# Folding the own degrees: three gathering copies and four sums in place of sixteen copies and one sum

### What does this kernel compute?

```python
def reference(x, adj, W, b):            # x 8192 x 256, adj 8192 x 8192, f32
    m = x.mean(-1, keepdims=True)
    v = ((x - m) ** 2).mean(-1, keepdims=True)
    h = jnp.maximum((x - m) / jnp.sqrt(v + 1e-5), 0.0)
    deg = adj.sum(axis=1)
    dis = (deg + 1e-8) ** (-0.5)
    a_norm = dis[:, None] * adj * dis[None, :]
    return x + (a_norm @ h) @ W.T + b
```

### What does the change do?

The buffer `folded` gets five places for each tile and quadrant of columns. The sum over 32 columns writes the first of these. Three copies bring the sums of quadrants 1 to 3 to the partitions of quadrant 0, into places 1 to 3; the fifth keeps the constant 1e-8. Four sums over these five, one for each quadrant of `dege_own`, read partitions 0 to 31 and write the partitions of the quadrant. GpSimd waits for all four. The buffer `parts` is gone, and the fold of a part waits for the four sums of the part before.

```diff
-        folded = sb("folded", [T, BANK // QUADRANT])
-        parts = sb("parts", [T, OWN_TILES, QUADRANTS + 1])
+        folded = sb("folded", [T, QUARTER_TILES, QUADRANTS, QUADRANTS + 1])
...
                 if e:
-                    dve.wait_ge(parts_taken, e * QUADRANTS * QUADRANTS)
-                nc.vector.tensor_reduce(folded[:, 0:QUADRANTS * count],
-                                        blocks[:, 0:T * count].rearrange("p (b k) -> p b k", k=QUADRANT), AX_X, ALU.add
-                                        ).then_inc(quadrants_folded, 1)
+                    dve.wait_ge(dege_own_ready, e * QUADRANTS)
+                nc.vector.tensor_reduce(folded[:, 0:count, :, 0],
+                                        blocks[:, 0:T * count].rearrange("p (m q k) -> p m q k", q=QUADRANTS, k=QUADRANT),
+                                        AX_X, ALU.add).then_inc(quadrants_folded, 1)
                 dve.wait_ge(quadrants_folded, e + 1)
+                for of in range(1, QUADRANTS):
+                    nc.vector.tensor_copy(folded[0:QUADRANT, 0:count, :, of],
+                                          folded[of * QUADRANT:(of + 1) * QUADRANT, 0:count, :, 0]
+                                          ).then_inc(quadrants_gathered, 1)
+                dve.wait_ge(quadrants_gathered, (e + 1) * (QUADRANTS - 1))
                 for to in range(QUADRANTS):
-                    for of in range(QUADRANTS):
-                        nc.vector.tensor_copy(
-                            parts[to * QUADRANT:(to + 1) * QUADRANT, first:first + count, of],
-                            folded[of * QUADRANT:(of + 1) * QUADRANT, 0:QUADRANTS * count].rearrange(
-                                "p (m q) -> p m q", q=QUADRANTS)[:, :, to],
-                        ).then_inc(parts_taken, 1)
-                dve.wait_ge(parts_taken, (e + 1) * QUADRANTS * QUADRANTS)
-                nc.vector.tensor_reduce(dege_own[:, first:first + count], parts[:, first:first + count], AX_X, ALU.add
-                                        ).then_inc(dege_own_ready, 1)
+                    nc.vector.tensor_reduce(dege_own[to * QUADRANT:(to + 1) * QUADRANT, first:first + count],
+                                            folded[0:QUADRANT, 0:count, to, :], AX_X, ALU.add).then_inc(dege_own_ready, 1)
...
             def power_own(e):
-                pool.wait_ge(dege_own_ready, e + 1)
+                pool.wait_ge(dege_own_ready, (e + 1) * QUADRANTS)
...
-            nc.gpsimd.memset(parts[:, :, :], DEG_EPS).then_inc(fills_ready, 1)
+            nc.gpsimd.memset(folded[:, :, :, :], DEG_EPS).then_inc(fills_ready, 1)
```

More of the change, by code:

```diff
@@ L389, in build_program @@
         quadrants_folded = sem("quadrants_folded")
-        parts_taken = sem("parts_taken")
+        quadrants_gathered = sem("quadrants_gathered")
         dege_own_ready = sem("dege_own_ready")
```

### What does the profiler show before the change?

How to read it: one execution, slowest core, us unless ns; L and a number is a source line. 1 busy time by engine, 2 the same in 40 slices (tenths; PEclk the granted TensorE clock), 3 DMA queues, 4 the chain that set the end, 5 groups by cost and what they waited for, 6 DMA issues and landing times.

```text
span 693.1 us, 6436 instructions; the slowest of 8 cores (666.3 to 693.1 us)
## 1 busy us (share of the span) xinstructions
PE 522.3 (75%) x1272; PEld 260.1 (38%) x1272; DVE 357.8 (52%) x548; ACT 241.6 (35%) x370; POOL 392.3 (57%) x385
## 2 busy tenths in 40 slices
PE   0758658555525598876876684899699989999997
PEld 0423223222212243332332232344235546566886
DVE  3755554433543274453533744755376655654655
ACT  1434333222223153333332333332143334444551
POOL 2633633778998944456666686539887665100005
PEclk9999889887866699987788898899989999999999
DMA  7999999999999999999999999999999999999996
GB/s 291 427 421 427 424 424 424 421 421 422 420 420 418 424 386 415 421 422 417 426 423 423 421 409 420 366 411 419 422 378 410 407 422 380 381 416 423 425 415 239
DMA packets 41223, 282.10 MB, mean 407 GB/s; under 512 B 4576, under 2 KB 4704, under 8 KB 18912
## 3 DMA queue, kind: packets, MB, share of 16 engines
q1 hardware_dynamic: 38304, 276.45, 96.2%
q10 hardware_dynamic: 2880, 5.24, 2.1%
HBM read 279.58 MB, written 2.10 MB: 406 GB/s over the span
## 4 chain that ended last, share of the span: by engine, by line
DMA 69%; DVE 12%; PE 6%; POOL 6%; issue 3%; SPq 1%; ACT 1%; POOLq 1%; DVEq 0%; ACTq 0%
DMA row_sb<-rows 55%; DVE sums L677 8%; DMA at<-rows 6%; PE acc L543 6%; DMA at<-turned 6%; POOL at_sum L798 5%; DMA at<-x_own 3%; DVE parts L744 3%; POOL at L804 1%; POOLq L854 0%; ACT row_sb L613 0%; SPq L482 0%; DVE blocks L734 0%; DVE folded L738 0%; POOL dis_own L825 0%
## 5 line engine op out<-in xcount | busy, mean ns | idle before, releaser
L543 PE MATMUL acc<-at,xs 128*128 128x512 f32 (+1 forms) x752 | 364.2, 645 | 146.0 <-ACT xs L619 146.0
L798 POOL TENSOR_TENSOR at_sum<-at_sum,at 128x512 f32<-128x512 f32 (+1 forms) x282 | 324.6, 1151 | 136.3 <-DMA at<-turned 104.9
L677 DVE TENSOR_REDUCE sums<-row_sb 128x1 f32<-128x1368 f32 (+1 forms) x135 | 212.4, 1574 | 276.0 <-DMA row_sb<-rows 276.0
L543 PEld LDWEIGHTS acc<-at,xs 128*128 128x128 f32 x752 | 160.0, 217 | 345.5 <-issue 342.8
L613 ACT ACTIVATE row_sb<-row_sb 128x1368 f32<-128x1368 f32 (+1 forms) x135 | 180.6, 1338 | 285.4 <-DMA row_sb<-rows 285.0
L543 PE MATMUL acc<-at,hd_own 128*128 128x512 f32 (+1 forms) x280 | 106.4, 532 | 2.7 <-ACT hd_own L643 2.7
L808 POOL TENSOR_TENSOR dis<-dis,mhalf 128x1 f32<-128x1 f32 x48 | 26.4, 551 | 106.1 <-DVE dis L682 106.1
L543 PEld LDWEIGHTS acc<-at,hd_own 128*128 128x128 f32 x280 | 53.0, 190 | 55.4 <-issue 53.5
L619 ACT ACTIVATE xs<-xs,dis 128x256 f32<-128x256 f32 x44 | 22.3, 508 | 106.9 <-POOL dis L808 106.9
L702 DVE TENSOR_SCALAR xs<-xs,mv,rstd 128x256 f32<-128x256 f32 x48 | 33.4, 703 | 1.0 <-POOL rstd L814 1.0
L814 POOL TENSOR_TENSOR rstd<-vare,mhalf 128x2 f32<-128x2 f32 x24 | 17.0, 707 | 22.1 <-DVE vare L697 21.1
(11 more groups left out here) (42 smaller groups left out, 138.4 us busy)
## 6 DMA issues: line engine op xcount, KB each, us to landing
row_sb<-rows SPq DMA_DIRECT2D x90, 1368.0 KB, 12.0
row_sb<-rows SPq DMA_DIRECT2D x45, 1360.0 KB, 12.6
at<-turned SPq DMA_DIRECT2D x64, 512.0 KB, 13.9
at<-turned SPq DMA_DIRECT2D x31, 1024.0 KB, 12.9
at<-rows SPq DMA_DIRECT2D x6, 1368.0 KB, 15.0
xs<-x_others ACTq DMA_DIRECT2D x20, 256.0 KB, 7.9
at<-rows SPq DMA_DIRECT2D x2, 1360.0 KB, 15.0
hd_own<-x_own SPq DMA_DIRECT2D x4, 512.0 KB, 12.4
```

Source lines behind the costliest of these rows:

```text
L543: last = pe.matmul(acc[h][a][:, at_column:at_column + T * CHUNKS[c][5]], scaled[:, h * T:(h + 1) * T], chunk_tile(c, j), start=(k == FIRST ...
L677: nc.vector.tensor_reduce(row_sum(q), row_piece(q), AX_X, ALU.add).then_inc(dve_summed, 1)
L798: nc.gpsimd.tensor_tensor(columns, columns, chunk_tile(c, j), ALU.add).then_inc(chunk_added, 1)
```

### How fast was the old version?

| what | value |
|---|---|
| measured time, median of 3 runs | 693.87 us (693.61 to 694.84) |
| time of the profiled execution | 694.49 us |
| its span, slowest core | 693.1 us |
| spans of the four workers | 693.1, 690.4, 689.8, 689.2 us |
| spans of the idle cores | 666.3 to 666.6 us |
| busy: TensorE, VectorE, ScalarE, GpSimd | 522.3, 357.8, 241.6, 392.3 us |
| moved by DMA | 282.10 MB, mean 407 GB/s |
| shares of the span in the chain that ended last | DMA 69%, DVE 12%, PE 6%, POOL 6% |
| VectorE copies `parts<-folded` | 96, 23.7 us busy, mean 246 ns |

### What did the forecast say?

The prediction took the loads, at about 424 GB/s, to bound the kernel for most of the span. It summed 3 us from recovered loads and 1.3 us from latency to 4.3 us, giving 689.5 us, range 685.8 to 692.8.

### What happened to the run time?

Change in run time: -0.62%.

The changed kernel takes 690.03 us (median of five runs, 689.12 to 690.24), against 693.87 us for the kernel before; the ratio is 0.9938, with a 95% interval of 0.9915 to 0.996. The profiled execution took 690.12 us. Its workers' spans are 686.8, 687.9, 687.9 and 688.7 us, where they were 693.1, 690.4, 689.8 and 689.2: the worker that was slowest gained 6.3 us, the fastest 0.5.

A forecast was written before the change was run, and what follows sets the result against it.

The forecast's parts named there:

- The forecast saving of 15 us on VectorE: Own-degree folds: 17 small operations a part become 7, saving about 1.9 us, 3 to 5 beside GpSimd's additions; six parts, about 15.
- The first term of the sum, the loads: Loads held by VectorE's late piece sums while own degrees are folded: 3 us recovered of 5.7 us lost.
- the three stretches where the load rate fell: Where own degrees are folded: loads at 387, 367 and 379 GB/s against 424, losing 1.5, 2.3 and 1.9 us.
- The second term, the latency: Late chain from a part's last sum through GpSimd, ScalarE and 38.10 us of matmuls to last loads: 1.3 of 1.9 us counts.
- The way to the other side: Work only pulled ahead into a later TensorE wait, or low clock falls elsewhere for longer: 695.9 us; chance of slower 0.05.

### Why was the prediction nearly right on the time, and what it had wrong?

**The main cause.** VectorE spends 15.3 to 15.9 us less on the own degrees on each worker. This brings forward two chains that end close together: the loads, which wait for VectorE's piece sums, and TensorE's matmuls, which wait for the own degrees at the third and the fifth part. On the four workers, before the change, GpSimd's last addition to a loaded tile ended 0.3 to 2.4 us before TensorE's last matmul. The time is that of the later chain on the slowest worker, so the gain needs both. With copies put behind the sums, so that VectorE was held 18.3 us again but the third part's degrees stayed early, the kernel took 695.58 us and nothing was left of the gain of 3.8 us. With the sums only put later in VectorE's order, so that VectorE stayed free but the degrees came about as late as before, it took 691.89 us against 693.80 for the kernel before: half was left.

**The time.** 689.5 us was forecast (685.8 to 692.8) and 690.03 measured. The forecast saving of 15 us on VectorE was 15.3 to 15.9: undisturbed copies at 0.19 us each, and 3.6 and 3.9 us saved in two parts where copies had been lengthened beside GpSimd's additions. Changed to sums of the same size, which were not lengthened, with their number kept at sixteen, the kernel gained 2.2 us of the 3.8, so the lengthening was about half of the cost.

**The first term of the sum, the loads.** The prediction said that every microsecond in which the loads stand still is added to the end, and took 3 us as recovered in the three stretches where the load rate fell. On the worker it read, 3.6 came back (379 GB/s became 420 in the third). That they are added to the end one for one is the step that the traces do not bear out. Three of the four workers had ended through TensorE before the change, and all four do after. Only the worker at 693.1 us, which the page shows, ended through its loads, and even there TensorE was close behind: its last matmul ended at 688.9 us, and on the three other workers the end came 3.7 us after that, which gives 692.5 us as an estimate. So the last loads by themselves held this worker up by about 0.6 us of the 6.3 that it gained. The rest is in TensorE's chain: its run at the third part starts 3.6 us earlier (514.32 to 510.74 us), and a wait of 1.8 us at the fifth part is gone. Faster loads help there too, as the third part's fold begins 2.3 us earlier (505.89 to 503.62 us), but what they save is not a sum beside TensorE's waits.

**The second term, the latency.** 1.3 us was taken for TensorE, from a wait at the fifth part, through 38.1 us of matmuls, to the buffers of the last loads. That wait was there, 1.79 us on the slowest worker and 1.00 on the one at 690.4 us, whose chain ran from it straight through TensorE to the end; both are gone, so place and size were about right. What the prediction left out is the same wait at the third part: all four workers had it before (0.9 to 1.6 us), and after it two have 0.6 us and two none. On the worker at 690.4 us the two waits, 1.48 and 1.00 us, are its whole gain of 2.5. When the sums of all parts were put later again, the run at the third part began at 512.9 to 514.3 us (510.7 to 512.7 with the change), and the kernel lost 1.9 us.

**What the early degrees did not bring.** The degrees of the third part come 2.9 to 6.2 us earlier on the four workers, but GpSimd has its power behind additions in its fixed order and starts it only 2.8 us after the last sum, so it is 0.2 to 3.5 us earlier. On two workers TensorE is then still at work on the matmuls ahead, which end at 511.8 and 512.7 us. The second of these is the worker that was fastest before: its matmuls ahead also began 1.0 us later than before (502.84 us against 501.83), it gained only 0.5 us, and it is the slowest now.

**The way to the other side.** The prediction feared that work pulled ahead would only run into a later wait or a longer stretch at the lower clock. A part of it did: the lead at the third part is cut by GpSimd's order. The mean granted clock of the workers was 0.884 to 0.895 before and 0.879 to 0.888 after, but from the start of the 400 matmuls to the end it took 176 us in both, so no loss came of it there.

The total was close in part by luck: the loads' term was counted in full, though it is not additive, and the wait at the third part was left out, and the two errors nearly cancelled.

What stays open is the exact price of each microsecond: the kernels with copies added or sums put later move the two chains by amounts that differ a little from those of the change. Which worker is slowest also changes from run to run (the kernel before took 692.1 to 696.8 us in 19 runs), while the chains were read in one execution of each kernel.

### What carries over to other kernels?

Before a chain is priced, look at what ended last on every core, not only on the slowest: where two chains end within a few microseconds of each other, a saving counts only as far as both move, and the test is to put back one effect at a time. Then look at each wait of the engine that ends last: on one worker here, two waits of 1.48 and 1.00 us were the whole gain of 2.5. Small operations on an engine in the middle can be paid twice, in what the engine then does late and in what waits for their result; count them, and look at their longest duration beside the median. An early result helps only if the next engine's order lets it be taken.

### What did the runs show of the hardware?

Small copies on VectorE were lengthened beside GpSimd's additions, to 1190 ns against a median of 161, and sums of the same size never were (96 of them, 144 to 158 ns, at the same place in the kernel). The Trainium skill, SBUF — State Buffer, section "SBUF: two separate sides", says that VectorE, in an instruction of a two-port mode, and GpSimd take a shared pair of ports by a lock, each for a whole instruction, and that the other waits. By that rule the trace agrees for the copies: in the third part before, five of sixteen lasted 0.64 to 1.16 us while GpSimd's additions of 0.73 and 1.27 us ran beside them. In the fifth part before, where GpSimd stood idle, all sixteen lasted 0.16 to 0.17 us. No run took the additions away at the same place, so that they are the cause rests on this coincidence.

Ten copies that read and wrote the partitions of one quadrant took 0.81 to 0.84 us where nothing disturbed them, 0.08 us each; ten of the same size that went from quadrant to quadrant took 1.89 to 1.92 us, 0.19 each:

```profile
564.31 0.81 DVE L754 COPY filler<-folded 32x2 f32<-32x2 f32 x10
```

```profile
591.20 1.89 DVE L755 COPY filler<-folded 32x2 f32<-32x2 f32 x10
```

The first line is the filler within a quadrant, the second the one across quadrants. The duration of one is nearly the same (medians 150 and 160 ns); what differs is that the first overlap, as ten of 150 ns would take 1.5 us one after the other. The Trainium skill, VectorE: DVE Perf Modes, section "Two Vector instructions with no wait between them", has a rule for it: an instruction whose input or output starts in another quadrant than the one before it is held until all earlier ones have finished. By that rule the trace agrees, and it covers the sixteen old copies too, which followed each other at 0.19 us.
